# Layer 1's edge loops written out, indices read from the table, and 16 of 1,564 gathered columns fetched row by row by SyncE

**Profile.** The page is one execution under the profiler, slowest core; times in us unless marked ns, Lnnn a source line. Parts: engine busy times, 40 slices in busy tenths (PEclk is TensorE's granted clock), DMA queues, the critical chain, the costliest instruction groups (busy, mean ns, idle before and its releaser), DMA issues. The chain is left out here.

```text
span 4665.0 us, 59907 instructions
## 1 busy us (share of the span) xinstructions
PE 3402.1 (73%) x14248; PEld 2059.9 (44%) x14248; DVE 2639.9 (57%) x6097; ACT 1226.8 (26%) x3291; POOL 3319.0 (71%) x3465
## 2 busy tenths in 40 slices
PE   1288888888998999999676666666666666666644
PEld 0144444444444444444565444444444444444433
DVE  8788888787666666666564333333333333333337
ACT  7211111111222222222464222222222222222223
POOL 0277777777777777776675777777777777777765
PEclk9999999999999999999898888888888888888865
DMA  4177777776777777777685555555555555555533
GB/s 128 55 254 254 264 255 264 258 268 249 267 261 260 264 265 263 266 260 262 199 246 175 161 156 158 154 160 158 158 156 156 158 158 158 159 157 155 160 106 120
DMA packets 369286, 931.37 MB, mean 200 GB/s; under 512 B 82719, under 2 KB 148935, under 8 KB 319081
## 3 DMA queue, kind: packets, MB, share of 16 engines
q1 hardware_dynamic: 191032, 561.69, 33.1%
q0 software_dynamic: 119296, 264.20, 21.0%
q10 hardware_dynamic: 58800, 103.64, 6.6%
HBM read 389.92 MB, written 539.28 MB: 199 GB/s over the span
## 5 line engine op out<-in xcount | busy, mean ns | idle before, releaser
L1008 POOL DMA_INDIRECT e_rows<-h_dram,index x1564 | 1521.7, 973 | 666.9 <-issue 476.4
L911 POOL DMA_INDIRECT e_rows<-message_dram,e_staged x1564 | 1476.8, 944 | 505.0 <-issue 442.0
L1057 DVE SCALAR_TENSOR_TENSOR e_best<-e_best,mask,e_z 128x512 f32<-128x512 f32 x1564 | 1168.6, 747 | 518.1 <-PE e_z L1093 419.2
L1093 PE MATMUL e_z<-fc_w,e_hT 128*128 128x512 f32 x3128 | 1436.5, 601 | 0.2 <-DVE e_best L1057 0.2
L1318 PE MATMUL e_z<-e_rows,ident_wide 128*128 128x512 f32 x782 | 534.0, 771 | 522.5 <-DMA e_rows<-message_dram,e_staged 522.0
L1093 PEld LDWEIGHTS e_z<-fc_w,e_hT 128*128 128x128 f32 x3128 | 571.4, 194 | 558.1 <-issue 475.5
L1378 DVE SCALAR_TENSOR_TENSOR e_total<-e_total,mask,e_message 128x128 f32<-128x128 f32 x1564 | 542.3, 347 | 271.6 <-ACT e_message L1348 99.2
L1129 ACT COPY e_hT<-e_turned 128x512 f32<-128x512 f32 x391 | 228.9, 585 | 1669.3 <-PE e_turned L1085 1647.6
L904 DVE COPY e_staged<-index 128x4 int32 (+1 forms) x392 | 75.0, 192 | 985.6 <-PE e_z L1321 983.8
L1321 PEld LDWEIGHTS e_z<-wm_attr,e_attrT 128*128 128x128 f32 x3128 | 498.4, 227 | 251.2 <-issue 251.2
L1348 ACT ACTIVATE e_message<-e_z 128x512 f32<-128x512 f32 x391 | 227.6, 582 | 1060.5 <-PE e_z L1321 1058.6
(11 more groups left out here) (182 smaller groups left out, 2414.4 us busy)
## 6 DMA issues: line engine op xcount, KB each, us to landing
best_dram<-e_best SPq DMA_DIRECT2D x391, 1024.0 KB
result_dram<-e_total ACTq DMA_DIRECT2D x391, 256.0 KB
e_attr<-in_edge_attr_dram SPq DMA_DIRECT2D x391, 224.0 KB
e_rows<-h_dram,index POOLq DMA_INDIRECT x1564
e_rows<-message_dram,e_staged POOLq DMA_INDIRECT x1564
e_attr<-in_edge_attr_dram SPq DMA_DIRECT2D x391, 30.0 KB
h_dram<-h SPq DMA_DIRECT2D x14, 448.0 KB, 3.0
after_own<-own_dram SPq DMA_DIRECT2D x14, 448.0 KB
```

The costliest lines, as they stand in the source:

```text
L911: pool.indirect_dma_start(rows[:, ch, j, :], None, table, bass.IndirectOffsetOnAxis(staged[:, ch, j:j + 1], 0)).then_inc(landed[ch], 16)
L1008: pool.indirect_dma_start(rows[:, ch, j, :], None, mem.h_dram, bass.IndirectOffsetOnAxis(mem.index[edges.n][:, c + j:c + j + 1], 0)).then_ ...
L1057: dve.scalar_tensor_tensor(best[:, ch, j, :], state, mem.mask[edges.n][:, c + j:c + j + 1], z[j][:], ALU.add, ALU.max).then_inc(scanned, 1)
L1093: pe.matmul(z[j][:], hT[:, k, j, :], mem.fc_w[:], start=True, stop=True).then_inc(z_ready[j], 1)
```

**Starting point.**

| what | value |
|---|---|
| time, median of 3 runs | 4665.4 us (4664.96 to 4669.58) |
| profiled execution | 4666.76 us |
| its span | 4665.0 us |
| GpSimd (POOL) busy | 3319.0 us, 71% |
| TensorE matmul (PE) busy | 3402.1 us, 73% |
| VectorE (DVE) busy | 2639.9 us, 57% |
| ScalarE (ACT) busy | 1226.8 us, 26% |
| layer 1's gathers, line 911 | first starts at 2524.5 us, last at 4476.8 us |

**Computes.**

```python
src, dst = (edge_index[0], edge_index[1])
msg_in = jnp.concatenate([x[src], edge_attr], axis=-1)
msg = jax.nn.relu(msg_in @ W_msg + b_msg)
summed = jax.ops.segment_sum(msg, dst, num_segments=n)
...
h = jnp.concatenate([x, mean_msg], axis=-1) @ W_upd + b_upd
...
return jax.nn.relu(h + x)
```

**Change tried.** Layer 1's loops of all five engines are written out over the 391 groups. The staging tile and its copies are gone: a gather reads its column of indices from the table itself, and waits for the buffer by TensorE's own semaphore. Every 24 groups, 16 times in all, the last column of one group is not gathered: SyncE loads its 128 row numbers into SBUF, puts sixteen at a time into registers, and fetches the 128 rows with a transfer each, 16 rows in three groups, between the attribute loads. They land in a tile of two buffers, and TensorE adds them with a matmul of their own. The fetch of a column begins 29 groups ahead of its use. The diff, cut to its core:

```diff
--- before.py
+++ after.py
@@ -871,25 +871,17 @@
     return r * (CH // 2) + ch // 2
 
 
-def over_groups(eng, step, rows, tail):
-
-
-    def row(r, chunks):
-        for ch in chunks:
-            def lagged(f, n):
-                if not isinstance(r, int) or r > 0 or ch >= n:
-                    f(*before(r, ch, n))
-            step(r, ch, lagged)
-    row(0, range(CH))
-    assert (rows - 1) % UNROLL == 0
-    with eng.Fori(0, (rows - 1) // UNROLL) as i:
-        for k in range(UNROLL):
-            row(i * UNROLL + (k + 1), range(CH))
-    row(rows, range(tail))
+def over_groups(step, rows, tail):
+
+    for g in range(rows * CH + tail):
+        def lagged(f, n):
+            if g >= n:
+                f((g - n) // CH, (g - n) % CH)
+        step(g // CH, g % CH, lagged)
 
 
 def is_group(r, ch, *those):
-    return isinstance(r, int) and (r, ch) in those
+    return (r, ch) in those
 
 
 def column(r, ch, j, width):
@@ -897,19 +889,69 @@
     return r * (CH * J * width) + (ch * J + j) * width
 
 
-def stage_indices(dve, s, index, staged, staged_ready, used, passed, r, ch):
-
-    reach(dve, used[ch], r)
-    dve.sem_inc(passed, 1)
-    dve.tensor_copy(staged[:, ch, :], index[:, bass.ds(column(r, ch, 0, 1), J)]).then_inc(staged_ready[ch], 1)
-
-
-def gather_group(pool, table, staged, staged_ready, rows, begun, landed, r, ch):
-    pool.wait_ge(staged_ready[ch], r + 1)
-    pool.sem_inc(begun, 1)
-    for j in range(J):
-        pool.indirect_dma_start(rows[:, ch, j, :], None, table, bass.IndirectOffsetOnAxis(staged[:, ch, j:j + 1], 0)
-                                ).then_inc(landed[ch], 16)
+
+
+SIDE_LOAD = 16
+
+
+class SideRows:
+
+
+
+    def __init__(self, nc, ctx, semaphore, s, mem, name, every, lead, table, place_of, groups, gap=None):
+        self.nc, self.s, self.mem, self.every, self.table, self.place_of = nc, s, mem, every, table, place_of
+        period = P // SIDE_LOAD * every
+        self.starts, self.uses = [], {}
+        for start in range(0, groups, period):
+            use = start + period + lead
+            if use < groups and not (gap and start < gap[1] and use >= gap[0]):
+                self.uses[use] = len(self.starts)
+                self.starts.append(start)
+        self.rows = ctx.enter_context(nc.sbuf_tensor(f"side_{name}_rows", [P, 2, s.d], F32))
+        self.numbers = ctx.enter_context(nc.sbuf_tensor(f"side_{name}_numbers", [1, 2, P], I32))
+        self.landed, self.numbers_landed = ([semaphore(f"side_{name}_{x}{k}") for k in range(2)]
+                                            for x in ("landed", "numbers_landed"))
+        self.loaded = None
+
+    def take_numbers(self, queue, i):
+
+        use = next(g for g, k in self.uses.items() if k == i)
+        n, c = self.place_of(use)
+        queue.dma_start(self.numbers[0:1, i % 2, :], self.mem.index[n][:, c + J - 1:c + J]
+                        ).then_inc(self.numbers_landed[i % 2], 16)
+
+    def fetch(self, queue, engine, g, until_used):
+
+        i = max(k for k, start in enumerate(self.starts) if start <= g)
+        after = g - self.starts[i]
+        if i + 1 < len(self.starts) and g == self.starts[i + 1] - 1:
+            self.take_numbers(queue, i + 1)
+        if after >= P // SIDE_LOAD * self.every:
+            return
+        if after == 0:
+            queue.wait_ge(self.numbers_landed[i % 2], (i // 2 + 1) * 16)
+            if i >= 2:
+                until_used(queue, next(u for u, k in self.uses.items() if k == i - 2))
+        first, part = after // self.every * SIDE_LOAD, after % self.every
+        if part == 0:
+            _, self.loaded = self.nc.values_load_multi_w_load_instructions(
+                self.numbers[0:1, i % 2, first:first + SIDE_LOAD], engines=(engine,), min_val=0,
+                max_val=self.s.nodes - 1,
+                skip_runtime_bounds_check_because="a node's number, which the reference itself indexes with")
+        for r in range(SIDE_LOAD * part // self.every, SIDE_LOAD * (part + 1) // self.every):
+            queue.dma_start(self.rows[first + r:first + r + 1, i % 2, :], self.table[bass.ds(self.loaded[r], 1), :]
+                            ).then_inc(self.landed[i % 2], 16)
+
+    def wait_landed(self, eng, g):
+
+        i = self.uses[g]
+        eng.wait_ge(self.landed[i % 2], (i // 2 + 1) * (16 * P))
+        return self.rows[:, i % 2, :]
+
+
+def gathers_until(sides, g):
+
+    return sum(J - any(n in side.uses for side in sides) for n in range(g % CH, g + 1, CH))
 
 
 
@@ -1245,12 +1287,13 @@
         def sb(name, shape, dt=F32):
             return ctx.enter_context(nc.sbuf_tensor("e1_" + name, shape, dt))
 
-        staged_ready, landed, attr_landed, attr_turned, z_ready, stored = (
-            sems(x) for x in ("staged_ready", "landed", "attr_landed", "attr_turned", "z_ready", "stored"))
+        landed, attr_landed, attr_turned, z_ready, stored = (
+            sems(x) for x in ("landed", "attr_landed", "attr_turned", "z_ready", "stored"))
         attrT_ready, relu_done = sems("attrT_ready", 2), sems("relu_done", 2)
-        begun, passed, summed, cleared = (semaphore(f"e1_{x}") for x in ("begun", "passed", "summed", "cleared"))
-
-        staged = sb("staged", [P, CH, J], I32)
+        summed, cleared = (semaphore(f"e1_{x}") for x in ("summed", "cleared"))
+
+        by_sync = SideRows(nc, ctx, semaphore, s, mem, "sync1", 3, 5, mem.message_dram, lambda g: (BY_DST, g * J),
+                           s.groups)
         rows = sb("rows", [P, CH, J, D])
         attr = sb("attr", [P, CH, J * D])
         attrT = sb("attrT", [P, 2, J, P])
@@ -1266,8 +1309,13 @@
         @block.gpsimd
         def _(pool):
             def step(r, ch, lagged):
-                gather_group(pool, mem.message_dram, staged, staged_ready, rows, begun, landed, r, ch)
-            over_groups(pool, step, s.rounds, s.tail)
+                reach(pool, z_ready[ch], r)
+                for j in range(J - (r * CH + ch in by_sync.uses)):
+                    c = column(r, ch, j, 1)
+                    pool.indirect_dma_start(rows[:, ch, j, :], None, mem.message_dram,
+                                            bass.IndirectOffsetOnAxis(mem.index[BY_DST][:, c:c + 1], 0)
+                                            ).then_inc(landed[ch], 16)
+            over_groups(step, s.rounds, s.tail)
 
         @block.sync
         def _(sp):
@@ -1285,19 +1333,10 @@
                 sp.dma_start(attr[P - 1:P, ch, :], lowest[:, at if of_lowest else slice(0, J * D)]
                              ).then_inc(attr_landed[ch], 16)
 
-            full_rounds, odd = full_groups // CH, full_groups % CH
-            for ch in range(CH):
-                load(0, ch, True)
-            with sp.Fori(1, full_rounds) as r:
-                for ch in range(CH):
-                    load(r, ch, True)
-            for ch in range(CH):
-                load(full_rounds, ch, ch < odd)
-            with sp.Fori(full_rounds + 1, s.rounds) as r:
-                for ch in range(CH):
-                    load(r, ch, False)
-            for ch in range(s.tail):
-                load(s.rounds, ch, False)
+            by_sync.take_numbers(sp, 0)
+            for g in range(s.groups):
+                load(g // CH, g % CH, g < full_groups)
+                by_sync.fetch(sp, mybir.EngineType.SP, g, lambda eng, n: eng.wait_ge(z_ready[n % CH], n // CH + 1))
             for ch in range(CH):
                 sp.wait_ge(stored[ch], (s.rounds + (ch < s.tail)) * 16)
 
@@ -1313,9 +1352,14 @@
 
             def combine(r, ch):
                 k = ch % 2
-                pe.wait_ge(landed[ch], (r + 1) * (16 * J))
+                pe.wait_ge(landed[ch], gathers_until((by_sync,), r * CH + ch) * 16)
                 reach(pe, relu_done[k], of_two(r, ch))
-                pe.matmul(z[k][:], mem.ident, rows[:, ch], start=True, stop=False)
+                if r * CH + ch in by_sync.uses:
+                    fetched = by_sync.wait_landed(pe, r * CH + ch)
+                    pe.matmul(z[k][:, 0:J - 1, :], mem.ident, rows[:, ch, 0:J - 1], start=True, stop=False)
+                    pe.matmul(z[k][:, J - 1, :], mem.ident, fetched, start=False, stop=False)
+                else:
+                    pe.matmul(z[k][:], mem.ident, rows[:, ch], start=True, stop=False)
                 pe.wait_ge(attrT_ready[k], of_two(r, ch) + 1)
                 for j in range(J):
                     mm = pe.matmul(z[k][:, j, :], attrT[:, k, j, :], mem.wm_attr[:], start=False, stop=j == J - 1)
@@ -1326,7 +1370,7 @@
                 lagged(combine, 1)
                 if ch == 1:
                     select_span(search, pe, all_edges, r)
-            over_groups(pe, step, s.rounds, s.tail)
+            over_groups(step, s.rounds, s.tail)
             combine(*last)
 
         @block.scalar
@@ -1334,7 +1378,7 @@
             def copy_attrT(r, ch):
                 k = ch % 2
                 act.wait_ge(attr_turned[ch], r + 1)
```

(10 more changed lines are left out.)

**Outcome.** About level: a run takes 0.41% less time than it did.

The changed kernel takes 4647.55 us (median of 7 runs, 4644.29 to 4650.08) against 4665.4 us before (4664.8 to 4669.58); the ratio is 0.9959, 95% interval 0.9949 to 0.9970. The profiled execution took 4647.55 us, with a span of 4645.8 us.

The account below looks back on a forecast made before the run. GpSimd's gather pitch was taken to bound layer 1: 16 gathers less at 1.248 us save 20.0 us from 4665.4 us, with loops, direct indices and SyncE's fetches costing next to nothing. Forecast 4,646 us, range 4,636 to 4,664.

Parts of the forecast that it names:

- GpSimd's pace: In layer 1, GpSimd was taken to bound the stage, its 1,564 gathers 1.248 us apart: 0.944 us work, about 0.3 us issue.
- The sum, 16 gathers x 1.248 us = 20.0 us: On GpSimd in layer 1, taking 16 of 1,564 gathers off was to save 20.0 us.
- the last gather ends the stage: In layer 1, each gather less on GpSimd was to take 1.248 us off the stage's end.
- the written-out loops and the direct indices move nothing: In layer 1, neither should move the gather pitch; layer 0 already ran that form at 1.247 us each.
- 63 us of GpSimd's idle time: In the stage that changes, only 63 us of idle time was counted as waits for a staged index or another wait.
- layer 0's gathers have the higher mean, 973 ns: Layer 0's 973 ns against 944 was said to come with VectorE's sort beside its first part, which layer 1 lacks.
- SyncE has room: On SyncE, three attribute loads (3.8 us) and 16 rows (8.2 us) take 12.0 of 15.0 us, leaving 3 for the register load.
- The way to the other side: If a row with its register-load share holds SyncE 0.8 us, attributes come late, adding some 210 us; slower overall had 0.18.

**Why the prediction was right.**

**The main cause is GpSimd's pace: 16 gathers less, at 1.25 us each.** In the kernel before, GpSimd issued layer 1's 1,564 gathers 1.249 us apart, almost without a wait; in the changed one it issues 1,548 at the same pitch, and layer 1's last gather starts at 4457.0 us instead of 4476.8 us. With the changed loops but all columns gathered and none fetched, the kernel took 4667.54 us, where the kernel before took 4666.61 us beside it. With the 16 columns neither gathered nor fetched it took 4647.66 us, and with them fetched by SyncE 4647.55 us.

**The sum, 16 gathers x 1.248 us = 20.0 us, held.** The spans differ by 4665.0 - 4645.8 = 19.2 us and the medians by 17.9 us; taking the same 16 gathers off the written-out loops gave 19.3 us with the fetches in place and 19.9 us without. The runs of one kernel scatter over 5 to 6 us, so the 2 us between 17.9 and 20.0 cannot be put down to anything. That the last gather ends the stage was read rightly: in both traces the program ends 188 to 189 us after its start.

The DMA engines were busy for 0.53 of the stage before and 0.54 after, so what was saved is GpSimd's time and not the DMA engines'. The Trainium skill says in "DMA: Bandwidth & Descriptors", Rules for kernel authors, that spreading transfers over SyncE, ScalarE and GpSimd gives no bandwidth, since all use the same 16 DMA engines, and "only saves sequencer issue time". The traces agree with the second half; the first is not tested here, as the DMA engines were not what the stage waited for.

**That the written-out loops and the direct indices move nothing was right.** The prediction argued it from layer 0, whose gathers already ran in that form at 1.247 us each. The run with these alone shows it: ratio 1.0000, interval 0.9991 to 1.0009, each gather at 947 ns against 944. VectorE lost its index copies there, TensorE's wait for VectorE's comparisons fell from 147.4 to 8.5 us, and the time did not change, because neither engine set it; TensorE's wait for gathered rows rose from 522.0 to 635.6 us. The prediction counted 63 us of GpSimd's idle time as waits for a staged index; 28.5 us of it is the stage's start, and the rest, 0.305 us at a time, is no longer than the idle time before any other gather, so there was nothing to win.

That layer 0's gathers have the higher mean, 973 ns, because of the sort on VectorE beside its first part was only argued. In the trace before, the 608 of them up to 1,000 us, while the sort runs, take 1007 ns in the mean and the 802 from 1,200 to 2,200 us take 944, which fits; in the changed kernel the mean of all is 972 ns, and no run took the sort away.

**That SyncE has room was right, with a row put too high and the register load not sized.** In three groups SyncE loads the edge attributes three times, puts sixteen row numbers into registers and fetches sixteen rows. The prediction put a row at 0.51 us, from the pitch of the attribute loads, came to 12.0 us without the register load, and had for that only what was left, 3 us. A row measured 0.41 us, and the register load lengthened the queue by 1.25 us. Three groups so take SyncE about 1.28 + 1.28 + 2.53 + 16 x 0.41 = 11.7 us of the 15.0 that GpSimd needs, and SyncE's waits in the changed kernel, 411.2 us over the stage or 3.2 us in three groups, are about the rest. That the register load fitted was not known beforehand. With the fetches added to all 1,564 gathers the kernel took 4666.83 us, ratio 1.0001, interval 0.9992 to 1.0010: no price shows.

**The way to the other side exists, at a higher rate.** The prediction named a SyncE that is held too long and brings the attributes late as the way to a slower kernel. At sixteen rows in two groups instead of three it comes about: SyncE takes 10.5 us for two groups where GpSimd needs 9.8, SyncE's own waits go from 411.2 to 4.8 us, TensorE's wait for attributes goes from 13.2 to 726.3 us, and the kernel takes 4770.56 us, though it has eight gathers less than the changed one. A count from the changed kernel's trace had put it at 4,700 us: 0.3 us too little for two groups, which is as much again as the difference of the two paces it was to be taken from.

**What to carry to other kernels.**

Where one engine issues the same instruction back to back and the profile shows no wait before it, count the gain of a change as its pitch times the number of instructions taken off it, here 16 x 1.25 us; loops, copies and waits on other engines were worth nothing here, even where one of those waits fell by 139 us. Work handed to another queue was free here up to that queue's room and then dear: one column is 1.25 us on GpSimd and 128 x 0.41 = 52 us on SyncE. Count what the receiving queue takes in the time of the pacing engine, and leave a margin, since a pace near the edge is a small difference of two sums.

**What the runs showed of the hardware.**

Writing out the loops of five engines brings instruction transfers into the stage, seen in the trace's DMA queues (packets, MB, share of 16 engines) of layer 1, before and after:

```profile
q14 instruction: 5, 0.04, 0.0%
q8 instruction: 2, 0.03, 0.0%
```

```profile
q8 instruction: 52, 0.85, 0.2%
q14 instruction: 108, 0.88, 0.2%
```

They go from 7 packets to 160 and from 0.07 to 1.73 MB. The run with the loops written out and no row fetched has 111 packets and 1.33 MB, and shows no time for it (ratio 1.0000); with the fetches added and nothing gathered less, the ratio is 1.0001.

A register load of sixteen numbers from SBUF took a median of 1225 ns on SyncE (1132 to 1571), three times a row's 0.41 us; this is the trace's line for it:

```profile
L937 SPq TENSOR_LOAD <-side_sync_numbers x128: 1132/1225/1571, 2525.6 to 4390.4; - x128
```

Of the 0.41 us of a row of 512 bytes, 0.228 us is the issue itself. The single-row load of 2 KB of attributes had the same median before and 253 ns in the changed kernel; the cause of that difference was not isolated. These are the row's lines:

```profile
L942 SPq FUSED_REGOPS  x2048: 37/37/51, 2526.9 to 4403.4; - x187
L942 SPq MOVE side_sync_rows<-message_dram x2048: 29/29/42, 2527.0 to 4403.5; - x187
L942 SPq DMA_DIRECT2D side_sync_rows<-message_dram x2048: 224/228/350, 2527.1 to 4403.5; - x187
```

Two register instructions of 37 and 29 ns make the address; the rest of the pitch, about 0.12 us, the records leave without a name.
